# Perceiver block: the inner layer of the feed-forward turned by a DMA transpose from SBUF to SBUF

### Which function is being tuned?

```python
def bitlinear(x, W, b):
    w_scale = clip(mean(abs(W)), EPS)
    Wq = clip(round(W / w_scale), -1, 1) * w_scale
    x_scale = clip(max(abs(x), axis=-1), EPS)
    xq = clip(round(x * (127 / x_scale)), -128, 127) * (x_scale / 127)
    return einsum('bnd,hd->bnh', xq, Wq) + b

x = x + cross_attention(layernorm(x), ctx)      # per sequence: 64 queries, 1601 keys, width 512
x = x + self_attention(layernorm(x))            # 16 heads of 32, causal
h = gelu(bitlinear(layernorm(x), W1, b1))       # 512 -> 2048
x = x + bitlinear(h, W2, b2)                    # 2048 -> 512
```

### What does the change do?

In the loop (pairs 0 to 5) the 16 products with the identity and ScalarE's two copies are replaced by one DMA transpose from SBUF to SBUF, issued on ScalarE's queue once both halves of `hq` are written. `f_out` waits for its completion. TensorE's transpositions of probabilities no longer wait for the copies out of banks 3 and 4. The next pair's rounding waits for the DMA before it writes over `hq`. The tail (the last two pairs) keeps the products with the identity; only the counts of its waits are changed.

```diff
@@ TensorE
             def f_turn_hidden(j, n, bank):
                 f = Ffn(j)
                 pe.wait_ge(sem("hq"), 2 * j + n + 1)
+                if j == NP - LAG and n == 0:
+                    pe.wait_ge(sem("hq_turned"), 16 * j)
                 to = bank.bitcast(BF16)
@@ f_out(j, bank)
-                pe.wait_ge(sem("hqt0_out"), j + 1)
-                pe.wait_ge(sem("hqt1_out"), j + 1)
+                if j < NP - LAG:
+                    pe.wait_ge(sem("hq_turned"), 16 * (j + 1))
+                else:
+                    pe.wait_ge(sem("hqt0_out"), j - NP + LAG + 1)
+                    pe.wait_ge(sem("hqt1_out"), j - NP + LAG + 1)
@@ the loop of TensorE
                 score(i, 2)
-                if j is not None:
-                    pe.wait_ge(sem("fh_out"), 4 * j + 4)
-                    f_turn_hidden(j, 0, banks[3])
-                    f_turn_hidden(j, 1, banks[4])
                 score(i, 3)
...
+                if j is not None:
+                    pe.wait_ge(sem("fh_out"), 4 * j + 4)
                 probs(i, 0)
-                if j is not None:
-                    pe.wait_ge(sem("hqt0_out"), j + 1)
-                elif i == 0:
+                if i == 0:
                     wait_unit(pe, 6 + 1)
                 probs(i, 1)
-                if j is not None:
-                    pe.wait_ge(sem("hqt1_out"), j + 1)
-                elif i == 0:
+                if i == 0:
                     wait_unit(pe, 6 + 2)
@@ ScalarE
+            def hq_turn(j):
+                act.wait_ge(sem("hq"), 2 * j + 2)
+                act.wait_ge(sem("f_o"), j)
+                act.dma_start_transpose(Ffn(j).hq_t, Ffn(j).hq).then_inc(sem("hq_turned"), 16)
@@ the loop of ScalarE
                     gelu(j)
-                    hq_out(j, 0, banks[3])
-                    hq_out(j, 1, banks[4])
+                    hq_turn(j)
@@ VectorE, quant_x2(j)
-                if j > 0:
-                    dve.wait_ge(sem("f_hqt"), 2 * j)
+                if 0 < j <= NP - LAG:
+                    dve.wait_ge(sem("hq_turned"), 16 * j)
+                elif j > NP - LAG:
+                    dve.wait_ge(sem("f_hqt"), 2)
```

More of the change, by code:

```diff
@@ L440, in f_out_last @@
                     if k % 8 == 0:
-                        pe.wait_ge(sem(f"hqt{k // 8}_out"), j + 1)
+                        pe.wait_ge(sem(f"hqt{k // 8}_out"), j - NP + LAG + 1)
                     mm = nc.tensor.matmul(bank, f.hq_t[:, k, :], w2_t[:, k, :], start=(k == 0), stop=(k == F // P - 1))
@@ L729, in _ @@
             f_turn(jb, banks[2])
-            pe.wait_ge(sem("hqt0_out"), ja + 1)
-            pe.wait_ge(sem("hqt1_out"), ja + 1)
+            pe.wait_ge(sem("hqt0_out"), 1)
+            pe.wait_ge(sem("hqt1_out"), 1)
             for n in range(4):
@@ L789, in gelu @@
                     nc.scalar.activation(part, part, ACT.Gelu).then_inc(sem("gelu"), 1)
+            def hq_turn(j):
+                act.wait_ge(sem("hq"), 2 * j + 2)
+                act.wait_ge(sem("f_o"), j)
+                act.dma_start_transpose(Ffn(j).hq_t, Ffn(j).hq).then_inc(sem("hq_turned"), 16)
             def hq_out(j, n, bank):
-                act.wait_ge(sem("f_hqt"), 2 * j + n + 1)
+                act.wait_ge(sem("f_hqt"), 2 * (j - NP + LAG) + n + 1)
                 copy(Ffn(j).hq_t[:, 8 * n:8 * n + 8, :].rearrange("p k q -> p (k q)"), bank.bitcast(BF16)).then_inc(sem(f"hqt{n}_out"), 1)
@@ L1031, in hq_out @@
             def hq_out(j, bank):
-                dve.wait_ge(sem("f_hqt"), 2 * j + 2)
+                dve.wait_ge(sem("f_hqt"), 2 * (j - NP + LAG) + 2)
                 vec.tensor_copy(Ffn(j).hq_t[:, 8:16, :].rearrange("p k q -> p (k q)"), bank.bitcast(BF16)).then_inc(sem("hqt1_out"), 1)
```

### What does the profiler show before the change?

One profiled execution on the slowest core, in us unless ns is written; L12 is line 12 of the kernel. 1 busy time (PEld: TensorE's weight loads), 2 busy tenths in 40 slices (PEclk: granted clock), 3 DMA queues, 4 the chain that ended last, 5 costly groups with the idle time before them and its releaser, 6 DMA issues.

```text
span 579.5 us, 8129 instructions
## 1 busy us (share of the span) xinstructions
PE 546.5 (94%) x3146; PEld 287.9 (50%) x3146; DVE 355.4 (61%) x702; ACT 183.1 (32%) x446; POOL 43.1 (7%) x50
## 2 busy tenths in 40 slices
PE   6999799888999999999999999999999999999886
PEld 3775254536445454536445644554463645445653
DVE  5245773983677347842795268725774479436975
ACT  0142115241134403541245113441153134411642
POOL 0000100100110011000200011001100020000010
PEclk9999799897999999999999999999999999999999
DMA  8999699878356836675666845683568460610000
GB/s 305 421 414 410 265 407 415 360 270 293 111 200 233 284 126 236 229 253 219 227 202 218 299 144 187 237 299 139 190 239 286 171 228 1 213 44 0 1 1 36
DMA packets 30470, 127.65 MB, mean 220 GB/s; under 512 B 3928, under 2 KB 4312, under 8 KB 28768
## 3 DMA queue, kind: packets, MB, share of 16 engines
q1 hardware_dynamic: 28992, 125.91, 59.0%
q10 hardware_dynamic: 1440, 1.22, 0.6%
HBM read 125.02 MB, written 2.10 MB: 219 GB/s over the span
## 4 chain that ended last, share of the span: by engine, by line
PE 72%; DVE 14%; DMA 8%; issue 2%; ACT 1%; SPq 1%; POOL 0%; DVEq 0%
PE psum L346 29%; PE psum L390 11%; PE psum L377 10%; PE psum L341 5%; DMA val_ring<-in_vals 5%; PE psum L469 4%; DMA x_in<-in_x 3%; PE psum L545 3%; DVE small L1023 3%; PE psum L492 2%; PE psum L397 2%; DVE f_arena L988 2%; DVE f_arena L989 2%; PE psum L507 2%; PE psum L481 1%
## 5 line engine op out<-in xcount | busy, mean ns | idle before, releaser
L390 PE MATMUL psum<-val_ring,p_t 128*64 128x512 f32 (+1 forms) x416 | 98.5, 612 | 5.1 <-DMA val_ring<-in_vals 4.9
L377 PE MATMUL psum<-key_ring,qk_t 128*64 128x400 f32 (+1 forms) x512 | 92.4, 505 | 0.0
L377 PEld LDWEIGHTS psum<-key_ring,qk_t 128*64 128x64 f32 x512 | 34.2, 136 | 50.0 <-issue 48.8
L390 PEld LDWEIGHTS psum<-val_ring,p_t 128*64 128x64 f32 (+1 forms) x416 | 28.0, 139 | 62.4 <-issue 45.5
L346 PE MATMUL psum<-wlat_t,x1n_t 128*128 128x512 f32 x128 | 57.9, 596 | 0.1
L346 PE MATMUL psum<-w_raw,f_arena 128*128 128x512 fp8e4 x240 | 54.3, 379 | 0.6 <-DVE f_arena L1009 0.6
L297 POOL TENSOR_TENSOR small<-small 128x1 f32<-128x1 f32 x24 | 19.1, 795 | 396.6 <-DVE small L949 396.6
L811 ACT ACTIVATE arena_a<-arena_a,small 128x64 f32<-128x64 f32 x112 | 37.2, 333 | 30.9 <-DVE small L1086 30.9
L346 PEld LDWEIGHTS psum<-w_raw,f_arena 128*128 128x128 bf16 x240 | 22.8, 98 | 34.2 <-issue 9.4
L346 PEld LDWEIGHTS psum<-wlat_t,x1n_t 128*128 128x128 f32 x128 | 23.6, 190 | 25.2 <-issue 24.3
L789 ACT ACTIVATE f_arena<-f_arena 128x512 f32<-128x512 f32 x28 | 17.7, 631 | 47.3 <-DVE f_arena L1016 47.3
(11 more groups left out here) (183 smaller groups left out, 753.4 us busy)
## 6 DMA issues: line engine op xcount, KB each, us to landing
val_ring<-in_vals SPq DMA_DIRECT2D x96, 512.0 KB
key_ring<-in_keys SPq DMA_DIRECT2D x48, 800.0 KB, 7.0
key_ring<-in_keys SPq DMA_DIRECT2D x16, 802.0 KB, 6.1
f_arena<-in_w SPq DMA_DIRECT2D x4, 1024.0 KB, 13.9
val_ring<-in_vals SPq DMA_DIRECT2D x8, 260.0 KB
f_arena<-in_fold SPq DMA_DIRECT2D x4, 512.0 KB, 5.4
x_in<-in_x SPq DMA_DIRECT2D x8, 256.0 KB, 2.7
w_raw<-in_w SPq DMA_DIRECT2D x2, 1024.0 KB, 17.7
```

Of the source, the lines that this page charges most:

```text
L377: mm = nc.tensor.matmul(bank[b * T:(b + 1) * T, 0:KEYS[c]], qk_t[:, 2 * h + kk, b * T:(b + 1) * T], key_unit(c, h)[:, kk, b, :], start=(h ...
L390: mm = nc.tensor.matmul(banks[0][b * T:(b + 1) * T, :], p_t[0:r, t, b * T:(b + 1) * T], val_ring[0:r, n % VSLOTS, b, :], start=(t == 0), s ...
```

### How long did it take before?

| | us |
|---|---|
| median of 3 runs (lowest to highest) | 581.56 (578.8 to 584.26) |
| the profiled execution: its own time / its span | 581.65 / 579.5 |
| TensorE matmuls busy | 546.5 (94% of the span) |
| VectorE busy | 355.4 (61%) |
| ScalarE busy | 183.1 (32%) |
| DMA from HBM | 125.02 MB, 219 GB/s over the span; the main queue's packets took 59.7% of the 16 engines between 270 and 350 us |
| share of the chain that ended last | PE 72%, DVE 14%, DMA 8% |
| TensorE's waits for values by DMA | 4.9 in 7 waits |

### What was expected?

The prediction took TensorE to set the pace, with VectorE nearly as full. It summed 581.6 us, minus 2 us gained, plus about 1 us for later loads and the issue, to 580.5 us, range 576 to 597 us.

### Did it help?

The edit cost 8.8% of the run time.

| | before | changed |
|---|---|---|
| median, lowest to highest, us | 582.05 (578.8 to 584.26), 4 runs | 638.59 (629.21 to 640.97), 4 runs |
| the profiled execution: time / span, us | 581.65 / 579.5 | 639.38 / 637.2 |
| TensorE busy, us | 546.5 | 546.6 |
| mean granted clock of TensorE | 0.985 | 0.943 |
| share of the chain: ACTq, DMA | not listed, 8% | 9%, 14% |

The ratio is 1.0877, with a 95% interval from 1.0789 to 1.0964.

What follows compares the result with a forecast made beforehand.

Steps and rivals of the forecast that it cites:

- What bounds the kernel there: Between 270 and 350 us, where the change acts, TensorE's products set the pace, with VectorE nearly as full.
- What the removal is worth: Turns removed in six iterations: 8.5 us off TensorE, 0.35 us each kept, 2 us; the rest waits before L481.
- The landing: Transpose DMA starting near 297 us lands in 6 to 12 us, before the second product, with 17 us of room.
- The issue: On ScalarE before the exponential: the DMA issue fits in 3.6 us to spare or costs some tenths.
- The way to the other side: Small pieces: transpose takes 21 us, TensorE waits 4 us before second products, about 605 us; slower by over 1%: 0.35.

### Why was the prediction wrong?

**The main cause.** In five of the six iterations the transpose and the next pair's key loads were issued within about 2 us of each other on two queues. In that mix the transpose landed 21 to 29 us after its issue instead of 4.3 to 4.7 us, and in four of six iterations its issue held ScalarE for 13.3 to 16.6 us. The exponential came late, and TensorE idled 41.9 us for it; in one more iteration ScalarE was let go after 1.34 us and TensorE idled 12.5 us for the landing itself. With one wait added that puts the key loads behind the transpose, and nothing else changed, the kernel took 576.84 us instead of 638.59 us, and every landing took 4.3 to 4.7 us. That takes back more than the whole loss of 56.5 us against the kernel before (638.59 - 582.05), so the loss comes from this meeting on two queues. With the transpose on SyncE's own queue instead, behind the key loads, it landed in 4.6 to 11.6 us and the kernel took 578.22 us.

**What bounds the kernel there: right.** I read TensorE as the engine that sets the pace, with VectorE nearly as full. With the turns left out and nothing in their place the kernel took 578.14 us beside 581.24 us, ratio 0.9931 (0.9899 to 0.9964).

**What the removal is worth: right in its mechanism, somewhat small in size.** I counted 0.35 us in each of six iterations, 2 us in all, and the rest of the 8.5 us as a new wait for VectorE. With the turns left out alone the gain was 4.0 us (2.1 to 5.9). In the profiled execution each iteration lost 1.43 us of turns and their wait and got back 0.73 us of waits for VectorE; 0.70 us was kept where I had counted 0.35 us. Most of the new wait (0.62 us) stood at the turns of the rotated keys and only 0.11 us before the later product, where I had put the whole of it.

**The landing: the first step that failed.** I put it between ordinary loads of 2.7 and 7.0 us and allowed for sharing, 6 to 12 us. For the transpose alone that was too high (4.3 us). For the case at hand it was far too low, because I took sharing as a matter of bytes: 0.5 MB beside 3.2 MB. Bytes do not account for it: beside the key loads the transpose landed in 21.5 to 28.9 us. It is 2080 packets of some 250 bytes; beside the key loads they took 9.3 to 14.9 us of all 16 engines, alone 2.8 us, and throughput fell below 100 GB/s for stretches, where the loads by themselves had run at 300 to 400 GB/s.
The Trainium skill, "DMA: Bandwidth & Descriptors", section "Queues, rings and completion order", states that each DMA engine takes turns between the queues that have work, one packet at a time. The traces agree with that in one respect: on two queues both sides were late, the transpose at 23.7 us (median) and the last two key loads at 18.3 to 23.7 us, while on the loads' own queue, behind the keys, it landed in 9.4 us. Turns alone do not say why the same packets also took three to five times the engine time; that stays open.

**The issue: the step that failed and cost the most.** I knew that ScalarE had 3.6 us to spare before the exponential, and expected the issue to fit or to cost some tenths; the sum had about 1 us for it and for later loads together. Alone it does fit: 1.3 to 2.0 us. I had treated it as a fixed price. In the mix it took 13.3 us or more in four of six iterations, and TensorE waited 41.9 us for the exponential. When the transpose was issued but nobody waited for its landing, the kernel still took 636.58 us (one run), with 40.2 us of waits for the exponential: the held ScalarE makes most of the loss without any wait for the landing. The rest moved to the values, where one wait was 10.5 us.

**The way to the other side: right in direction, wrong in place.** I named a landing of 21 us and TensorE waiting for it at the second product, 605 us in all. The landings were that late, but TensorE met the product's wait only once, 12.5 us; four times the held ScalarE had stopped it before it came there, each time for 9.1 to 12.4 us. I had priced the late landing at 4 us an iteration, for 21 us against 17 us of room; the landings took up to 28.9 us.
The Trainium skill, "VectorE: DVE Perf Modes", section "The three transpose paths", gives 1309 ns for one block of 128 x 128 in bf16 by DMA. Sixteen such blocks one after the other would be 21 us, an estimate from that page; the measurement, 4.3 us for all sixteen in one DMA, decides against adding them up.

**A second loss came with the idle time.** TensorE was busy 546.6 us in the changed kernel and 536.1 us with the key loads behind the transpose, for the same 3050 products: 10.5 us longer, at a mean granted clock of 0.943 against 0.991. After an idle stretch of 9.51 us the same 13 turns of the probabilities took 3.04 us instead of 1.58 us; the granted clock was 0.74 in the 14 us around them. So of the 64.0 us between the spans of these two kernels (637.2 and 573.2 us) 53.5 us were idle time and 10.5 us slower products.

**Still open.** What in the meeting makes it slow is not shown: the small packets, their number, or that it is a transpose. Two queues at once are not enough. At the start of the changed kernel four ordinary loads on ScalarE's queue run beside loads of 0.8 and 1 MB on SyncE's (19 to 36 us; the line of all packets, that of ScalarE's queue, and the first issue):

```profile
DMA packets 1480, 7.02 MB, mean 413 GB/s; under 512 B 416, under 2 KB 544, under 8 KB 672
...
q10 hardware_dynamic: 576, 0.39, 7.3%
```

```profile
19.52 0.33 ACTq L745 DMA_DIRECT2D bv_row<-in_rows  x1
```

Each was issued in 0.33 to 0.45 us and landed in 7.6 to 15.1 us, and the throughput was 413 GB/s. No run put an ordinary load of 2080 small packets in the place of the transpose.

Why the issue is short at times in the same mix is open too: 1.34 us in one iteration whose landing took 28.9 us, 16.6 us in another, with the key loads issued 2.0 us ahead in both. It is no accident of one execution: it was the fourth transpose that had the short issue, and it had it again (1.50 us) in the kernel where nobody waited for the landing. It decides which engine waits, but hardly how long: the iteration with the short issue lost 12.5 us, the others 9.1 to 12.4 us each.

### What carries over to other kernels?

Before a DMA transpose from SBUF to SBUF is issued, look at which loads stand on other queues at that moment: put it behind them on their own queue, or hold them back until it has landed; here one such wait was worth about 60 us. Issue it from an engine whose next instruction is in no hurry, since the issue itself lasted up to 16.6 us here, and read its cost as a range over the iterations of the trace, not as one number. And when work is taken off a full engine, look first at how much idle the next engine of the chain has: here 8.6 us less of turns and their waits gave about 4 us.

### What did the runs show that I had not expected?

- One and the same DMA instruction held its engine's sequencer for 1.34 to 16.6 us, and landed after 4.6 to 28.9 us, in one execution; with no key loads on another queue it was 1.3 to 2.0 us and 4.3 to 4.7 us.
- Mixing slowed both sides: the last two key loads of an iteration took 18.3 to 23.7 us beside the transpose, where the median before was 7.0 us.
- By itself the transpose from SBUF to SBUF of 128 x 2048 in bf16 lands in 4.3 to 4.7 us, and behind loads on the same queue in 9.4 us (median).
